# Centred x for the first dense layer, with its scale and first bias put elsewhere

### What is the reference?

```python
def _layernorm(x):            # without gain and bias
    return (x - mean(x)) * rsqrt(var(x) + 1e-5)

def _L0_ffn_ref(x, Wg, W1, b1, W2, b2):
    probs = jax.nn.softmax(x @ Wg, axis=-1)
    top_p, top_i = jax.lax.top_k(probs, 2)
    gates = zeros((T, 8)).at[arange(T)[:, None], top_i].set(top_p)
    h = jax.nn.gelu(jnp.einsum('td,edh->teh', x, W1) + b1[None])
    y = jnp.einsum('teh,eho->teo', h, W2) + b2[None]
    return jnp.einsum('te,teo->to', gates, y)
...
x = x + _L0_ffn_ref(_layernorm(x, axis=-1)[None], ...)[0]
```

### What does the change do?

The first dense block's `XN` is now `x - mean`, without the inverse deviation, so it no longer waits for GpSimd. The inverse deviation becomes the scale of the GELU in steps 1 to 15, and the bias seeds of these steps are multiplied by the deviation, which VectorE computes by a reciprocal. The logits are multiplied by the inverse deviation when they leave PSUM. In step 0 there is no seed: the product starts the bank, and then VectorE multiplies it by the inverse deviation and adds the bias, in the new `first_biased`. VectorE's order changes as well: `centre_x` stands ahead of the second split of chunk 0, and `first_biased` ahead of the last split of chunk 1. The counter `q_scale` becomes `scale_made`.

```diff
+L0F = Pipe("l0f", G_L0F, 16, 2, 0, 0, ACT.Gelu_apprx_tanh, ..., centred=True)
...
 # gpsimd, widen
+                if s == WIDE_SLOTS and pipe.centred:
+                    pool.wait_ge(sm(pipe.tag + "_first"), 1)
...
 # scalar, activate
-                    if pipe.lead == 0:
+                    if pipe.lead == 0 and pipe.centred and s > 0:
+                        act.activation(h[:, s % 2], pre[s % 2][:], pipe.act, scale=rstd[:, 1:2]).then_inc(h_ready, 1)
+                    elif pipe.lead == 0:
+                        if pipe.centred:
+                            act.wait_ge(sm(pipe.tag + "_first"), 1)
                         act.activation(h[:, s % 2], pre[s % 2][:], pipe.act).then_inc(h_ready, 1)
...
 # scalar, seed_bias
-                act.activation(pre[s % 2][:], bias_wide[:, s % WIDE_SLOTS], ACT.Copy).then_inc(bias_seeded, 1)
+                if pipe.centred:
+                    if s == 1:
+                        act.wait_ge(sm("scale_made"), SCALES[pipe.tag])
+                    act.activation(pre[s % 2][:], bias_wide[:, s % WIDE_SLOTS], ACT.Copy, scale=rstd[:, 0:1]).then_inc(
+                        bias_seeded, 2 if s == 1 else 1)
...
             act.wait_ge(sm("pre_opened"), 2)
-            seed_bias(L0F, 0)
-            seed_bias(L0F, 1)
             round_chunk(2)
...
             round_x("l0f", False)
+            seed_bias(L0F, 1)
             plain_x("l0f", "xlo")
...
 # tensor
-                        biased = pipe.biased is not None
+                        biased = pipe.biased is not None and not (pipe.centred and s == 0)
...
 # vector
+            def make_std(tag):
+                dve.wait_ge(sm("rstd"), nth("rstd", tag))
+                dve.reciprocal(rstd[:, 0:1], rstd[:, 1:2]).then_inc(sm("scale_made"), 1)
+
+            def first_biased(pipe):
+                dve.wait_ge(sm("wide_in"), 16 * WIDE_SLOTS * (1 if pipe is L0F else 2))
+                dve.wait_ge(chunk_done, pipe.chunk(0) + 1)
+                dve.scalar_tensor_tensor(out=pre[0][:], in0=pre[0][:], scalar=rstd[:, 1:2], in1=bias_wide[:, 0],
+                                         op0=ALU.mult, op1=ALU.add).then_inc(sm(pipe.tag + "_first"), 1)
...
             var_of_halves("l0f")
+            centre_x("l0f")
             split_part(0, 1, 1)
-            normalise_x("l0f")
+            make_std("l0f")
             split_part(0, 2, 1)
...
             low_x("l0f")
             split_part(0, 3, 1)
             split_part(1, 0, 2)
-            logits_in("l0f", E8)
+            dve.wait_ge(sm("logits"), nth("logits", "l0f"))
+            link(dve.tensor_scalar(row[:, 0, 0:E8], ms[:, 0:E8], rstd[:, 1:2], None, ALU.mult))
             negative_max("l0f", E8)
+            first_biased(L0F)
             split_part(1, 2, 2)
```

More of the change, by code:

```diff
@@ L31 @@
 BRIDGE = {"l0g": 0, "l0f": 11, "l1g": 9, "l1f": 35, "l2g": 9, "l2f": 23, "l3g": 11, "l3f": 3}
+SCALES = {'l0f': 1, 'l3g': 2}
 BRIDGE_L3G_OUT = (15, 21)
@@ L64, with __init__ @@
 class Pipe:
-    def __init__(self, tag, g0, n, per_expert, turned, summed, act, lead=0, biased=None, widened=None, rounded=0, routed=1):
+    def __init__(self, tag, g0, n, per_expert, turned, summed, act, lead=0, biased=None, widened=None, rounded=0, routed=1, centred=False):
         self.tag, self.g0, self.n, self.U = tag, g0, n, per_expert
@@ L73, in __init__ @@
         self.rounded, self.routed = rounded, routed
+        self.centred = centred
     def chunk(self, s):
@@ L87, in first_looped @@
         return 4 if self.lead else 8
-L0F = Pipe("l0f", G_L0F, 16, 2, 0, 0, ACT.Gelu_apprx_tanh, biased=0, widened=0, rounded=2, routed=0)
+L0F = Pipe("l0f", G_L0F, 16, 2, 0, 0, ACT.Gelu_apprx_tanh, biased=0, widened=0, rounded=2, routed=0,
+           centred=True)
 L2F = Pipe("l2f", G_L2F, 32, 4, 16, 8, ACT.Gelu, biased=16, widened=16 - WIDE_SLOTS, rounded=2, routed=0)
@@ L546, in seed_bias @@
                     act.wait_ge(widened, at(pipe.widened + s - WIDE_SLOTS + 1, 4, it))
-                act.activation(pre[s % 2][:], bias_wide[:, s % WIDE_SLOTS], ACT.Copy).then_inc(bias_seeded, 1)
+                if pipe.centred:
[3 more added lines that the diff above has]
+                        bias_seeded, 2 if s == 1 else 1)
+                else:
+                    act.activation(pre[s % 2][:], bias_wide[:, s % WIDE_SLOTS], ACT.Copy).then_inc(bias_seeded, 1)
             def high_b2(n):
@@ L701, in _ @@
             act.wait_ge(chunk_done, G_L3G + 1)
-            act.wait_ge(sm("q_scale"), 1)
+            act.wait_ge(sm("scale_made"), 2)
             act.activation(h[:, 0], pre[0][:], ACT.Copy, scale=row[:, 7, 5:6]).then_inc(sm("l3g_q"), 1)
@@ L1669, in _ @@
             dve.wait_ge(sm("rstd"), nth("rstd", "l3g"))
-            dve.tensor_scalar(row[:, 7, 5:6], rstd[:, 1:2], DK ** -0.5, None, ALU.mult).then_inc(sm("q_scale"), 1)
+            dve.tensor_scalar(row[:, 7, 5:6], rstd[:, 1:2], DK ** -0.5, None, ALU.mult).then_inc(sm("scale_made"), 1)
             low_x("l3g")
```

### Where does the old version spend its time?

One profiled execution on the slowest core, in us unless ns is written; L12 is line 12 of the kernel. 1 busy time (PEld: TensorE's weight loads), 2 busy tenths in 40 slices (PEclk: granted clock), 3 DMA queues, 4 the chain that ended last, 5 costly groups with the idle time before them and its releaser, 6 DMA issues.

```text
span 547.6 us, 8423 instructions
## 1 busy us (share of the span) xinstructions
PE 535.5 (98%) x2816; PEld 447.0 (82%) x2816; DVE 503.3 (92%) x500; ACT 429.2 (78%) x452; POOL 101.1 (18%) x72
## 2 busy tenths in 40 slices
PE   7899999999999999999999999999999999999998
PEld 7778888888788888888888888888967778888887
DVE  7899999988898888999999999999898999989996
ACT  6788888884487879888888888888856387887883
POOL 2053340001000003443443453310000000000000
PEclk9999999999999999999999999999999999999999
DMA  8989999996089875999999999999962479999910
GB/s 285 397 299 424 421 421 395 367 335 237 22 326 354 311 296 232 344 348 347 357 366 348 357 360 335 362 353 351 422 264 77 182 276 369 360 349 348 350 69 19
DMA packets 27726, 170.19 MB, mean 311 GB/s; under 512 B 4915, under 2 KB 5300, under 8 KB 7725
## 3 DMA queue, kind: packets, MB, share of 16 engines
q1 hardware_dynamic: 26966, 168.48, 80.7%
q10 hardware_dynamic: 734, 1.37, 0.8%
HBM read 169.58 MB, written 0.26 MB: 310 GB/s over the span
## 4 chain that ended last, share of the span: by engine, by line
PE 86%; DVE 6%; ACT 2%; issue 1%; POOL 0%; DVEq 0%; ACTq 0%; POOLq 0%
PE pre L757 36%; PE y L757 34%; PE tp L785 6%; PE y L777 2%; PE pre L777 2%; DVE w_lo L1259 2%; ACT w_hi L448 1%; PE wt L799 1%; PE wt L1064 1%; PE ms L812 1%; PE tp L792 1%; DVE st_halves L1204 1%; PE ms L777 1%; DVE XN L1225 0%; ACT x_hi L461 0%
## 5 line engine op out<-in xcount | busy, mean ns | idle before, releaser
L1259 DVE TENSOR_TENSOR w_lo<-raw,w_hi 128x2048 fp32r<-128x2048 f32 x144 | 337.6, 2369 | 20.8 <-ACT w_hi L448 19.6
L448 ACT ACTIVATE w_hi<-raw 128x2048 fp32r<-128x2048 f32 x151 | 286.1, 1917 | 0.0
L521 ACT ACTIVATE hT_hi<-tp 128x512 fp32r<-128x512 f32 x66 | 39.5, 599 | 53.9 <-PE tp L785 53.8
L757 PE MATMUL pre<-w_hi,x_hi 128*128 128x512 f32 x288 | 77.9, 392 | 1.1 <-ACT x_hi L461 1.1
L757 PE MATMUL pre<-w_lo,x_hi 128*128 128x512 f32 x288 | 77.5, 391 | 0.5 <-DVE w_lo L1259 0.5
L757 PE MATMUL pre<-w_hi,x_lo 128*128 128x512 f32 x288 | 77.3, 390 | 0.0
L757 PE MATMUL y<-w_hi,hT_hi 128*128 128x512 f32 x252 | 73.9, 415 | 0.0
L757 PE MATMUL y<-w_lo,hT_hi 128*128 128x512 f32 x252 | 68.1, 392 | 0.2 <-DVE w_lo L1259 0.2
L757 PE MATMUL y<-w_hi,hT_lo 128*128 128x512 f32 x252 | 67.7, 390 | 0.0
L757 PEld LDWEIGHTS pre<-w_lo,x_hi 128*128 128x128 f32 x288 | 53.8, 188 | 12.5 <-DVE w_lo L1259 1.2
L757 PEld LDWEIGHTS pre<-w_hi,x_hi 128*128 128x128 f32 x288 | 53.4, 188 | 12.7 <-issue 1.9
(11 more groups left out here) (398 smaller groups left out, 528.7 us busy)
## 6 DMA issues: line engine op xcount, KB each, us to landing
raw<-in_chunks SPq DMA_DIRECT2D x156, 1024.0 KB, 5.6
bias_wide<-in_L_ffn_b SPq DMA_DIRECT2D x4, 256.0 KB, 10.7
bias_wide<-in_L_ffn_b ACTq DMA_DIRECT2D x4, 256.0 KB, 6.4
side<-in_L_gnn_emb SPq DMA_DIRECT2D x1, 512.0 KB, 3.6
affine<-in_L_ffn_W SPq DMA_DIRECT2D x1, 512.0 KB, 6.0
side<-in_L_ffn_W SPq DMA_DIRECT2D x1, 512.0 KB, 10.6
affine<-in_L_gnn_ln_g SPq DMA_DIRECT2D x2, 256.0 KB, 6.8
affine<-in_L_gnn_ln_b SPq DMA_DIRECT2D x2, 256.0 KB, 7.2
```

The source lines that it names most:

```text
L448: act.activation(w_hi[:, g % SPLIT_SLOTS], raw[:, g % RAW_SLOTS], ACT.Copy).then_inc(w_hi_ready, 4)
L521: act.activation(hT_hi[:, (s - 1) % 2], tp[:].rearrange("p (c n) -> p c n", n=P), ACT.Copy).then_inc(hT_hi_ready, 1)
L757: last = pe.matmul(dst, xs[:, k], ws[:, k], start=start and i == 0, stop=stop and i == len(passes) - 1, skip_group_check=seeded)
L1259: dve.tensor_tensor(w_lo[:, i], raw[:, g % RAW_SLOTS], w_hi[:, i].bitcast(F32), ALU.subtract).then_inc(w_lo_ready, 4)
```

### How fast was the old version?

| what | before |
|---|---|
| median of 3 runs | 549.88 us |
| the profiled execution's own time | 549.31 us |
| its span | 547.6 us |
| TensorE matmul busy | 535.5 us (98%) |
| VectorE busy | 503.3 us (92%) |
| ScalarE busy | 429.2 us (78%) |
| GpSimd busy | 101.1 us (18%) |
| chain that ended last | PE 86%, DVE 6%, ACT 2%, issue 1% |

### What did the forecast say?

TensorE was taken to bound the kernel, with VectorE setting its pace at the block's start. A VectorE delay of 2.1 us less 0.3 us regained gave 549.9 + 1.8 = 551.7 us, 80% range 550.5 to 552.5 us.

### What happened to the run time?

New time over old: 1.0039, so close to no change.

The changed kernel takes 551.31 us (median of 7 runs, 551.12 to 552.78), the kernel before beside it 549.37 us (7 runs, 549.31 to 550.03). The ratio is 1.0039, 95% interval 1.0029 to 1.0048: slower, by 1.9 us of the medians. It lies in the forecast range of 550.5 to 552.5 us, 0.4 us under the 551.7 us that was forecast. The forecast added 1.8 us to 549.9 us, the median of three runs; the kernel before beside the changed one was 0.5 us lower.

A forecast was written before the change was run, and what follows sets the result against it.

The forecast's parts named there:

- the chain of the forecast: Start of the block: VectorE waits for the first product, adds the bias (0.74 us), starts chunk 1's last split 2.1 us late.
- A delay of VectorE ahead of TensorE's wait reaches TensorE in full: TensorE's 0.51 us wait for w_lo at 38.75 us: any VectorE delay before it is paid in full by TensorE.
- Nothing behind that point: After TensorE's wait for w_lo at 38.75 us: nothing later gives TensorE's time back, so 1.8 us stays.
- the forecast's rival: Broadcasts no longer slow routing, splits' lead absorbs the wait, only 0.45 us saved: 549.4 us; no own chance, within 0.2%: 0.18.
- The first product's gain: End of the first product: only about 0.1 us earlier than 28.21 us, though the transposes can come about 1 us earlier.
- The part that was to come back: Routing after the splits: its operations meet fewer of GpSimd's broadcasts, which end at 35.37 us; 0.3 us comes back.
- 2.1 - 0.3 = 1.8 us: Chunk 1's last split starts at 28.9 instead of 26.78 us, 2.1 us late, less 0.3 us regained in the routing.

### Why was the prediction right?

**The cause.** The kernel became slower because VectorE, which set the pace at the start of the block, was made to wait for the first product and then to add its bias, ahead of weight splits that TensorE needs. With this part alone put into the kernel before, without centred x and without scaled copies, it took 551.66 us beside 549.32 us; with the bias put back on ScalarE in the changed kernel it took 549.29 us. The wait alone cost 1.7 us and a like operation alone 0.6 us. This is the chain of the forecast: VectorE waits for the first product, adds the bias, starts the last split of the second weight chunk late, and TensorE gets the delay at a later wait.

**"A delay of VectorE ahead of TensorE's wait reaches TensorE in full" held.** The kernel before has a wait of 0.51 us of TensorE for `w_lo` at 38.75 us, the sign that VectorE has no slack there. The product's pass of `x_hi` by `w_lo` that starts there is called the late low pass. Its start and the span move together in every kernel that was profiled:

| kernel | late low pass against 38.75 us | span against 547.6 us |
|---|---|---|
| changed, step 0's bias on ScalarE | -0.45 us | -0.5 us |
| changed, split ahead of the bias operation | +0.56 us | +0.5 us |
| before, like operation alone | +0.70 us | +0.7 us |
| before, wait alone | +1.71 us | +1.7 us |
| changed, eight more dummy transposes ahead of the block (full clock) | +1.85 us | +1.8 us |
| before, bias operation with its wait | +2.26 us | +2.2 us |
| changed (lower clock for 3 us) | +3.40 us | +3.4 us |

Nothing behind that point gives time back, as was forecast; TensorE is busy for 98% of the span. With this the forecast's rival falls, that the lead of the splits would absorb the wait and leave only a gain (549.4 us): the wait alone, put into the kernel before, took 551.01 us.

**The first product's gain was put too low.** The forecast was that centring early would end the first product only 0.1 us sooner. Its last pass started at 26.68 instead of 27.13 us, 0.45 us sooner. (This and the next figures are from the changed kernel with eight more dummy transposes, which was profiled at full clock.) VectorE's idle time of 0.45 us is gone, the two operations on x took 0.62 instead of 0.73 us, now without the scale, and the reciprocal took 0.16 us, which overlaps its neighbours. The bias operation so started at 27.85 us, not at about 28.15, and the split 0.67 us behind that start, though the operation took 0.76 us. In all, the last split of chunk 1 started 1.74 us late (28.52 against 26.78 us), not 2.1 us.

**The part that was to come back did not.** The forecast took 0.3 us off, since the routing would meet fewer of GpSimd's broadcasts. The routing did get faster by 0.35 us: from its first reciprocal to the next split it took 3.01 us before (33.40 to 36.41) and 2.66 us in that variant (35.60 to 38.26). But the two splits of chunks 2 and 3 took 5.42 instead of 4.96 us, 0.46 us more. They now started 0.79 us behind the first broadcast (29.65 against 28.86 us) and not 0.57 us ahead of it (27.92 against 28.49 us). In all eight kernels that were profiled they took 4.96 us where they started ahead of the broadcasts and 5.42 us where they started behind, also with the wait alone, which did not move the broadcasts. That the overlap is the reason was not tested apart from this. The net is 0.1 us lost. The true sum is 1.74 + 0.11 = 1.85 us instead of 2.1 - 0.3 = 1.8 us: two mis-sized terms that offset each other. That the total came closer than its parts is luck. The measured medians differ by 1.9 us, and by 1.83 us if only the changed kernel's runs at full clock are taken. The forecast time was 0.4 us too high although its difference was nearly right, because it was added to 549.9 us, where the kernel before took 549.37 us beside the changed one.

**The rival, that ScalarE's dearer work costs the time, falls.** Its copies with the deviation as scale took 0.69 us instead of 0.60 us, its GELUs 0.68 instead of 0.59, and the table load of 1.28 us came to stand behind the wait for VectorE. All scaled copies and GELUs are in the variant that ties with the kernel before. The late table load is in the one with the split put ahead of the bias operation (550.10 us), where it shows: TensorE waited 0.17 us for the GELU. But the late low pass waited 0.83 us for `w_lo` all the same, so this did not set the time. The Trainium skill, page "ScalarE: Activation LUTs", section "What ACT_TABLE_LOAD costs", says that a pointer operand of 128x1 adds about 93 ns to an ACTIVATE instruction and that the load takes about 1283 ns; these 0.09 us and 1.28 us agree with both. It adds a drain of about 1380 ns to a switch of tables. The trace of the kernel before shows no such gap on either side of the load: the exponential's last read ends at 27.28 us, the load runs from 27.30 to 28.58 us, and the GELU starts at 28.59 us.

**What the forecast did not contain** is the granted clock. In 2 of 7 runs of the changed kernel it cost a further 1.2 to 1.6 us; it is told below.

### What carries over to other kernels?

Before an operation is moved onto an engine, look in the trace for a later wait of the bottleneck on that engine: where there is one, even a short one (0.51 us here), a wait or an operation that is added ahead of it can be paid in full, as it was here. A wait elsewhere may be free: in the variant with the bias on ScalarE TensorE waited 1.11 us for the first seed, and the kernel took no longer. The dear part may be what the operation waits for rather than its work: here 1.45 us of waiting cost 1.7 us and 0.68 us of work 0.6 us, and putting one independent split ahead of the waiting operation gave 1.2 us back. Time saved ahead of a product is worth only as much as the last of its operands gains: x came 0.93 us sooner, the weight splits 0.5 us.

### What was not expected of the hardware?

**The granted clock fell in some runs of the kernels that centre x early, and in none of the others.** In the profiled execution of the changed kernel it was 0.50 (1.2 GHz) from about 25.7 to 29.1 us, and four matmuls of 128x512 took 1.84 us instead of 1.07. Before it fell, TensorE had idled for 0.39, 0.30 and 0.62 us between 21.8 and 24.7 us, and in between had transposed x and done one pass of the first product; then came the router's eight small matmuls. A profiled run of the variant with the split put ahead had the same idle times (0.38, 0.30 and 0.62 us) and kept the full clock. All in all, 9 of 29 runs of the three kernels that centre x early with the 11 dummy transposes of before had a mean clock of 0.997, and none of the 22 runs of the three variants that keep the old order, nor of the 37 runs of the kernel before beside them. Yet in the kernel before TensorE idled longer in one piece, 1.16 us, and kept the full clock. The price differed: 1.3 to 1.5 us over the median of the other runs (549.87 us) with the split put ahead, but only some 0.4 us (549.5 against 549.07 us) with the bias on ScalarE. There VectorE does not wait for the first product, so the lower clock may first use up the 0.56 us that TensorE idles at its wait for `w_lo`; this is argued, for the profile of that variant is one at full clock.

The Trainium skill, page "TensorE: Matmul & The Clock Gate", section "Part 1: The HAM clock gate (the "warmup" mystery)", says that the chip judges TensorE's activity in windows that run freely and do not start with the kernel, so that the moment of a change varies from run to run. That the same program dipped in some runs and not in others (2 of 7, 3 of 11 and 4 of 11) is in line with this. Which of the idle times or small matmuls makes the stretch critical stays open: the variant with eight more dummy transposes, whose idle times there were only 0.35 and 0.13 us, showed no dip, but five runs are too few.

**An operation of VectorE on eight columns took 0.87 us.** Scaling the router's row of 128x8 took that long (0.86 or 0.87 us) in each of these kernels, always while GpSimd was broadcasting; the scaling of the logits, also 128x8 but read from PSUM and with no broadcast running, took 0.23 us in the changed kernel. A comparison of 128x64 took 0.57 us in the kernel before and 0.22 us in the changed one, where it came later. Of the two splits of 128x2048 that run beside the broadcasts, in the kernel before the first, which started ahead of them, took 2.28 us and the second 2.75 us; in the changed kernel with more dummy transposes, where both started behind the first broadcast, the first took 2.75 us as well.
